# First gated FFN of a two-layer decoder: operands as three bf16 parts, down products inside the next block; operand loads of the first attention heads issued part by part

## The edit

The FFN's weights are converted from int32 to bf16 (exact up to 127) by one VectorE instruction, now placed before the cross attention. X is transposed block by block; ScalarE and VectorE split each transposed block, and each hidden tile, into three bf16 parts (high, middle, low), whose sum is the float32 value. Every float32 product becomes three bf16 products into the same PSUM bank. The down products of a block are placed behind gate and up of hidden tiles 2 and 3 of the next block, so that two sets of hidden buffers are used; the loops are unrolled. In the first attention the keys of heads 0 and 1 are loaded as soon as the keys' transposes are copied, then the queries of heads 0, 1 and 2 once all transposes are copied, then the keys of head 2, and the wait for the pads comes behind these loads (TensorE still waits for them). In the second 16-head attention the keys of three heads are loaded after 8 of the 16 operand blocks, their queries after 12.

```diff
--- before.py
+++ after.py
@@ -216,12 +216,21 @@
         qt0 = [at(21632 + i * 256, 256).rearrange("p (k q) -> p k q", k=KD) for i in range(2)]
         smx = at(22144, 16)
 
-        wg = at(23000, KD * F0).rearrange("p (k n) -> p k n", k=KD)
-        wu = at(24536, KD * F0).rearrange("p (k n) -> p k n", k=KD)
-        wd = at(26072, M0 * D).rearrange("p (m n) -> p m n", m=M0)
         w_ff0 = at(23000, 4608)
-        hT0 = at(0, M0 * 512).rearrange("p (m s) -> p m s", m=M0)
-        sg = [at(3072 + i * 512, 512) for i in range(2)]
+        wb = at(27608, 2304).bitcast(BF16)
+        wg = wb[:, 0:KD * F0].rearrange("p (k n) -> p k n", k=KD)
+        wu = wb[:, KD * F0:2 * KD * F0].rearrange("p (k n) -> p k n", k=KD)
+        wd = wb[:, 2 * KD * F0:].rearrange("p (m n) -> p m n", m=M0)
+        x_half = XT[:, :, :].rearrange("p k s -> p (k s)")
+        x3 = [x_half[:, 0:S].bitcast(BF16).rearrange("p (k s) -> p k s", k=KD),
+              x_half[:, S:2 * S].bitcast(BF16).rearrange("p (k s) -> p k s", k=KD),
+              at(19720, S).bitcast(BF16).rearrange("p (k s) -> p k s", k=KD)]
+        h3 = [[at(off + 1536 * p_, 1536).bitcast(BF16).rearrange("p (m s) -> p m s", m=M0) for p_ in range(3)]
+              for off in (0, 29912)]
+        hval = [at(13192 + i * 512, 512) for i in range(2)]
+        hrest = [at(14216 + i * 512, 512) for i in range(2)]
+        xrest = [at(15240 + i * 512, 512) for i in range(2)]
+        sg = [at(16264 + i * 512, 512) for i in range(2)]
 
         wqT = at(5000, HP * D).rearrange("p (h n) -> p h n", h=HP)
         wkT = at(7048, HP * D).rearrange("p (h n) -> p h n", h=HP)
@@ -284,7 +293,7 @@
             ld_op1_0 ld_op1_1 ld_op1_2 ld_nm1_0 ld_nm1_1 ld_nm1_2
             yi_ready lnroot lnvar lnstat normed
             sc_ready sc_used msk_read s_ready px_ready
-            sg_ready h_ready gu_ready
+            w_conv sg_ready h_ready gu_ready xr_done xm_done xl_done hh_done hr_done hm_done hl_done
             kf_full kf_ready ks_acc xk_step xk_copied qf_full qf_ready ks_full ksb_ready kv_full kv_ready
             den_full den_read rden_ready kvo_full kvo_copied bc_full bc_used ot_full ot_copied add_full add_done
             pj_zero xq_ready w1abs w1tot slab_ready yb_ready hb_ready hi_ready
@@ -347,9 +356,6 @@
                     sp_.dma_start(y, x).then_inc(A["ld_nm"][h % NB], 16)
 
             def operands(A, keys_of):
-                for h in range(NB):
-                    load_queries(A, h)
-                    keys_of(h)
                 load_maxima(A, 0)
                 for h in range(H):
                     if h + 1 < H:
@@ -368,8 +374,15 @@
                 g = DH * (h % 8)
                 load_keys(S1, h, [FK[n][g:g + DH, h // 8, :] for n in range(3)], CP)
 
+            RA.emptied(sp_, "qk0", 3)
+            keys0(0)
+            keys0(1)
+            RA.all_emptied(sp_, "qk0")
+            load_queries(S0, 0)
+            load_queries(S0, 1)
+            load_queries(S0, 2)
+            keys0(2)
             sp_.wait_ge(s["pads"], 13)
-            RA.all_emptied(sp_, "qk0")
             operands(S0, keys0)
 
             sp_.wait_ge(s["yi_ready"], 1)
@@ -401,9 +414,12 @@
                     x = kmt[32 * b:32 * b + CT, :]
                     y = bass.AP(tensor=row.tensor, offset=row.offset + 32 * b, ap=[[pitch, 1], [128, CT], [1, 32]])
                     sp_.dma_start(y, x).then_inc(s["km_loaded"], 16)
-            sp_.wait_ge(s["km_loaded"], 16 * 4 * NB)
-
-            sp_.wait_ge(s["low_done"], 5 + 16)
+            sp_.wait_ge(s["low_done"], 5 + 8)
+            for h in range(NB):
+                keys1(h)
+            sp_.wait_ge(s["low_done"], 5 + 12)
+            for h in range(NB):
+                load_queries(S1, h)
             operands(S1, keys1)
 
             RD.all_emptied(sp_, "v1")
@@ -646,26 +662,55 @@
 
 
 
-            pe.wait_ge(s["gu_ready"], 1)
-            transpose_tiles("xT1", X, normed=T)
+            def ff0_transposes(i):
+                for k in range(KD):
+                    o = RA.to_fill(pe, "xT1", 2 * i + k)
+                    if i:
+                        pe.wait_ge(s["xr_done"], 2 * i + k - 1)
+                    for q in range(4):
+                        if k == 0:
+                            pe.wait_ge(s["normed"], T + 4 * i + q + 1)
+                        last = pe.transpose(o[:, P * q:P * q + P], X[:, 4 * i + q, P * k:P * k + P], identf[:, :])
+                    last.then_inc(RA.full, 1)
+
+            def gate_up(i, m):
+
+                e = M0 * i + m
+                if e >= 2:
+                    pe.wait_ge(s["gu_ready"], e - 1)
+                for w, o in ((wg, bank[4 + 2 * (m % 2)]), (wu, bank[5 + 2 * (m % 2)])):
+                    for k in range(KD):
+                        for n in range(3):
+                            last = pe.matmul(o, w[:, k, P * m:P * m + P], x3[n][:, k, 512 * i:512 * i + 512],
+                                             start=k == 0 and n == 0, stop=k == KD - 1 and n == 2)
+                last.then_inc(s["h_ready"], 1)
+
+            def ff0_down(i, half):
+
+                pe.wait_ge(s["hl_done"], M0 * i + M0)
+                for q in (2 * half, 2 * half + 1):
+                    o = RD.to_fill(pe, "down", 4 * i + q)
+                    for m in range(M0):
+                        for n in range(3):
+                            last = pe.matmul(o[:, 0:D], h3[i % 2][n][:, m, P * q:P * q + P], wd[:, m, :],
+                                             start=m == 0 and n == 0, stop=m == M0 - 1 and n == 2)
+                    last.then_inc(RD.full, 1)
+
+            pe.wait_ge(s["w_conv"], 1)
+            ff0_transposes(0)
+            for i in range(4):
+
+                pe.wait_ge(s["xl_done"], 2 * i + 2)
+                for m in range(M0):
+                    gate_up(i, m)
+                    if m == 0 and i < 3:
+                        ff0_transposes(i + 1)
+                    if m in (2, 3) and i:
+                        ff0_down(i - 1, m - 2)
             RA.all_emptied(pe, "xT1")
-            with pe.Fori(0, 4) as i:
-                for m in range(M0):
-
-                    pe.wait_ge(s["gu_ready"], i * M0 + max(m, 1))
-                    for w, o in ((wg, bank[4 + 2 * (m % 2)]), (wu, bank[5 + 2 * (m % 2)])):
-                        for k in range(KD):
-                            last = pe.matmul(o, w[:, k, P * m:P * m + P], XT[:, k, bass.ts(i, 512)],
-                                             start=k == 0, stop=k == KD - 1)
-                    last.then_inc(s["h_ready"], 1)
-
-                pe.wait_ge(s["gu_ready"], i * M0 + M0 + 1)
-                for q in range(4):
-                    o = RD.to_fill(pe, "down", 4 * i + q, q % 2)
-                    for m in range(M0):
-                        last = pe.matmul(o[:, 0:D], hT0[:, m, P * q:P * q + P], wd[:, m, :],
-                                         start=m == 0, stop=m == M0 - 1)
-                    last.then_inc(RD.full, 1)
+            pe.wait_ge(s["xr_done"], 8)
+            ff0_down(3, 0)
+            ff0_down(3, 1)
 
 
             pe.wait_ge(s["ld_lin"], 112)
@@ -1069,13 +1114,50 @@
                         act.activation(pT[u][0:rows_, 4 * g:4 * g + n, :].rearrange("p j q -> p (j q)"),
                                        b[0:rows_, 0:P * n], ACT.Copy).then_inc(RA.free, 1)
             root(2)
-            copy_transposed("xT1", XT)
-            with act.Fori(0, 4) as i:
-                for m in range(M0):
-
-                    act.wait_ge(s["h_ready"], i * M0 + m + 1)
-                    act.activation(sg[m % 2], bank[4 + 2 * (m % 2)], ACT.Silu,
+
+            def x_high(n):
+                i, k = n // 2, n % 2
+                b = RA.to_empty(act, "xT1", n)
+                act.activation(x3[0][:, k, 512 * i:512 * i + 512], b, ACT.Copy).then_inc(RA.free, 1)
+
+            def x_middle(n):
+                i, k = n // 2, n % 2
+                act.wait_ge(s["xr_done"], n + 1)
+                act.activation(x3[1][:, k, 512 * i:512 * i + 512], xrest[n % 2], ACT.Copy).then_inc(s["xm_done"], 1)
+
+            def h_high(e):
+
+                i, m = e // M0, e % M0
+                act.wait_ge(s["gu_ready"], e + 1)
+                if i >= 2:
+                    act.wait_ge(RD.full, RD.start["down"] + 4 * (i - 1))
+                act.activation(h3[i % 2][0][:, m, :], hval[e % 2], ACT.Copy).then_inc(s["hh_done"], 1)
+
+            def h_middle(e):
+                i, m = e // M0, e % M0
+                act.wait_ge(s["hr_done"], e + 1)
+                act.activation(h3[i % 2][1][:, m, :], hrest[e % 2], ACT.Copy).then_inc(s["hm_done"], 1)
+
+            for n in range(2):
+                x_high(n)
+            for n in range(2):
+                x_middle(n)
+            for e in range(4 * M0 + 2):
+                i, m = e // M0, e % M0
+                if e < 4 * M0:
+
+                    act.wait_ge(s["h_ready"], e + 1)
```

(91 more changed lines are left out.)

## What the kernel has to compute

```python
x = _layernorm(x + _L0_attn_ref(x, ...))            # 16 heads, causal, ternary weights
x = _layernorm(x + _L0_xattn_ref(x, ctx_1024, ...)) # one head of 256 over 1601 keys
x = _layernorm(x + _L0_ffn_ref(x, w_gate, w_up, w_down))
x = _layernorm(x + _L1_attn_ref(x, ...))            # linear attention
x = _layernorm(x + _L1_xattn_ref(x, ctx_1024, ...)) # 16 heads over 1601 keys
x = _layernorm(x + _L1_ffn_ref(x, ...))

def _L0_ffn_ref(x, w_gate, w_up, w_down):           # int32 weights, -127 to 127
    wg, wu, wd = (w.astype(x.dtype) * (1.0 / 127.0) for w in (w_gate, w_up, w_down))
    gate = jnp.einsum('bsd,hd->bsh', x, wg)         # 256 -> 768
    up = jnp.einsum('bsd,hd->bsh', x, wu)
    h = jax.nn.silu(gate) * up
    return jnp.einsum('bsh,dh->bsd', h, wd)         # 768 -> 256
```

## Baseline

| | |
|---|---|
| time, median of 3 runs | 2296.51 us (2295.44 to 2299.6) |
| time of the profiled execution | 2295.32 us |
| its span | 2293.5 us |
| busy in the span: PE / VectorE / ScalarE | 1907.5 / 1462.0 / 1052.5 us |
| first FFN, first gate product to last down product (958.8 to 1089.8 us) | 131.0 us: PE busy 124.99, VectorE 29.39, ScalarE 19.16; granted clock 1.00 |
| last operand of the first attention copied (ScalarE, L1033) | 113.06 us |
| first product of the first attention | 125.67 us |
| bf16 transposes at 86.3 to 88.3 us | granted clock 0.50 |
| second 16-head attention: keys' and queries' loads begin / its first product | 1418.81 us / 1429.64 us, just after the last value tile was taken (L1616) |

### One profiled run, no edit

How to read it: one execution, slowest core, us unless ns; L and a number is a source line. 1 busy time by engine, 2 the same in 40 slices (tenths; PEclk the granted TensorE clock), 3 DMA queues, 4 the chain that set the end, 5 groups by cost and what they waited for, 6 DMA issues and landing times.

```text
span 2293.5 us, 67209 instructions
## 1 busy us (share of the span) xinstructions
PE 1907.5 (83%) x30476; PEld 1171.3 (51%) x30476; DVE 1462.0 (64%) x2013; ACT 1052.5 (46%) x1856; POOL 66.1 (3%) x43
## 2 busy tenths in 40 slices
PE   2258888888859999799999977699999999993696
PEld 1225555555426666455445434255555555551696
DVE  5757777777455555322213545788888787866697
ACT  3416666666722222211100013277777777783342
POOL 1000000000000000000230020000000000000000
PEclk8559999999969999899999998699999999996898
DMA  3021111111011111200000001001010101010000
GB/s 124 1 43 31 31 30 28 27 27 30 3 70 44 57 57 43 83 0 0 0 0 1 0 1 23 17 16 28 16 28 16 28 15 28 16 49 1 1 0 37
DMA packets 24042, 60.33 MB, mean 26 GB/s; under 512 B 13416, under 2 KB 13928, under 8 KB 22888
## 3 DMA queue, kind: packets, MB, share of 16 engines
q1 hardware_dynamic: 23784, 56.38, 10.2%
HBM read 29.99 MB, written 2.10 MB: 14 GB/s over the span
## 4 chain that ended last, share of the span: by engine, by line
PE 60%; DVE 25%; ACT 6%; issue 3%; DMA 2%; SPq 2%; DVEq 1%; POOL 0%; ACTq 0%
DVE mxp L1372 14%; PE ps L469 11%; PE ps L490 7%; PE ps L506 6%; ACT arena L1000 4%; PE ps L603 4%; PE ps L625 4%; PE ps L921 4%; PE ps L658 4%; PE ps L797 2%; PE ps L734 2%; PE ps L699 2%; PE ps L708 2%; PE ps L666 2%; SPq L347 2%
## 5 line engine op out<-in xcount | busy, mean ns | idle before, releaser
L1372 DVE TENSOR_REDUCE mxp<-ps 128x1 f32<-128x1024 f32 (+4 forms) x896 | 817.1, 953 | 229.8 <-PE ps L469 110.2
L1000 ACT ACTIVATE arena<-ps 128x512 f32<-128x512 f32 x1472 | 789.7, 568 | 366.0 <-PE ps L490 238.3
L490 PE MATMUL ps<-arena 99*32 99x512 bf16 (+3 forms) x5888 | 556.8, 369 | 37.0 <-DMA arena<-arena 27.0
L506 PE MATMUL ps<-arena 128*32 128x128 f32 (+3 forms) x11776 | 555.8, 265 | 0.1
L469 PE MATMUL ps<-arena 97*32 97x512 bf16 (+4 forms) x6656 | 462.0, 352 | 99.4 <-DVE mxp L1372 84.7
L506 PEld LDWEIGHTS ps<-arena 128*32 128x32 f32 x11776 | 314.5, 110 | 168.8 <-ACT arena L1000 0.8
L469 PEld LDWEIGHTS ps<-arena 97*32 97x32 bf16 x6656 | 149.9, 97 | 246.9 <-DVE mxp L1372 174.3
L490 PEld LDWEIGHTS ps<-arena 99*32 99x32 bf16 x5888 | 153.2, 94 | 120.4 <-ACT arena L1000 49.2
L603 PE MATMUL ps<-arena 128*128 128x512 f32 (+1 forms) x256 | 92.1, 512 | 7.8 <-DVE X L1471 5.8
L625 PE MATMUL ps<-arena 128*128 128x256 f32 (+1 forms) x416 | 92.7, 380 | 1.6 <-ACT arena L1069 1.6
L921 PE MATMUL ps<-arena 128*128 128x128 f32 x768 | 91.9, 277 | 0.1
(11 more groups left out here) (209 smaller groups left out, 1905.4 us busy)
## 6 DMA issues: line engine op xcount, KB each, us to landing
arena<-arena SPq DMA_DIRECT2D x288, 64.0 KB, 2.4
arena<-in_mask SPq DMA_DIRECT2D x16, 800.5 KB, 4.3
arena<-arena SPq DMA_DIRECT2D x96, 52.0 KB, 2.2
arena<-in_w_lin SPq DMA_DIRECT2D x1, 4096.0 KB, 12.3
arena<-in_w_ff SPq DMA_DIRECT2D x1, 2304.0 KB, 8.6
X<-in_x SPq DMA_DIRECT2D x1, 2048.0 KB, 7.8
arena<-arena SPq DMA_DIRECT2D x128, 2.0 KB
out_x<-X SPq DMA_DIRECT2D x1, 2048.0 KB, 6.3
```

What stands on the lines that cost most here:

```text
L490: last = pe.matmul(o[G * g:G * g + G, lo:QC], KT[h % NB][0:KROWS, P * j + G * g:P * j + G * g + G], QT[h % NB][0:KROWS, c * QC + lo:c * QC ...
L506: last = pe.matmul(o[G * g:G * g + G, P * c + G * b0:P * c + P], V[h % 2][:, j, :], Pr[u % 4].rearrange("p (b g i) -> p b g i", b=4, g=4)[ ...
L1000: act.activation(Pr[u % 4][:, lo:QC], SU[u % 2][:, lo:QC], ACT.Exp, scale=A["scale"]).then_inc(A["pr"], 1)
L1372: dve.tensor_reduce(mxp[:, t, a0 // 1024:a0 // 1024 + 1], o[:, 0:w], AX.X, ALU.max).then_inc(RW.free, 1)
```

## A guess before measuring

The prediction took TensorE to set the time in the first FFN, where the change acts most. Gains of 25 + 7 + 7 less 1.4, about 37.5 us, gave 2259 us, 8 times in 10 between 2250 and 2271.

## Measured

Faster: a run takes 1.8% less time than it did.

The changed kernel takes 2256.61 us (median of 4 runs, 2253.18 to 2257.14), the kernel before 2295.98 us beside it: ratio 0.9823, interval 0.9806 to 0.984, 39.4 us less. The profiled executions have spans of 2255.3 and 2293.5 us.

What follows compares the result with a forecast made beforehand.

Steps and rivals of the forecast that it cites:

- the FFN's products and waits: First FFN, first gate to last down product: 131 us becomes about 106, a gain of 25 us.
- The passes: First FFN: 288 bf16 products of 512 columns and 288 of 256 take about 94 us instead of 125.7.
- The waits at the blocks' ends: First FFN: TensorE's four waits for VectorE before each down series, 6.0 us in sum, go.
- The small terms: First FFN: transposes in the stream about 5 us, one wait for the last split about 5, lower clock at first about 2.
- The start: Layer norm's end to the FFN's first product: splitting ends near 952 instead of 958.8, a gain of 7 us.
- The conversion placed earlier: The cast of the FFN's weights, placed earlier, costs about 1.4 us.
- VectorE does not set the pace: First FFN, each hidden tile: VectorE's three steps take 2.1 us against TensorE's 2.6, so it should not set the pace.
- The first attention: Queries of head 0 land near 118.7 us instead of 125.67, a gain of 7 us.
- The second 16-head attention: It waits for value tiles, not loads, so the new load order gains nothing there.
- The way to a slower kernel: Short waits keep the FFN's clock at 0.50: 94 us become 188, time about 2353 us; slower given 0.03.

## Afterwards

### Why the prediction was right

The prediction summed 25 us from the FFN's products and waits, 7 from its earlier start and 7 from the first attention's loads, less 1.4 for the conversion of the weights placed earlier: 37.5 us, 2259 us. Measured were 39.4 us, 2256.61 us. The main cause is TensorE's work in the first FFN: three bf16 passes instead of float32's four, kept free of waits by placing the down products in the next block. From the first gate product to the next stage it takes 106.4 us instead of 131.0. Neither half does this by itself, as kernels with only one of them show:

| first FFN, us from first gate product to next stage | down in own block | down in next block |
|---|---|---|
| float32 | 131.0 (before) | 130.0 |
| three bf16 parts | 128.0 | 106.4 (changed) |

In the kernel before all transposes lie ahead of the stage and no product runs at half clock; in the other three, three groups of eight transposes lie inside the stage (2.6 us) and it starts at the lower clock (2.4 us in the changed kernel).

- **The passes.** The prediction put 94 us of bf16 products in place of 125.7 of float32. In the steady part 24 products of 512 columns took 5.18 us (952.65 to 957.83), 0.216 us each, and 18 of 256 columns 1.96, 0.109 each: 288 of both make 93.5 us. The Trainium skill, "TensorE: Matmul & The Clock Gate", section "Wait — 56ns, not 53.3ns?", states 215.7 ns from start to start for 512 columns at full clock; the trace agrees with 0.216 us. With four bf16 products instead of three in every place (the low part twice) the kernel took 2287.9 us, 31.3 more, where 96 x (0.216 + 0.109) is 31.2. So the pace is that of the passes.
- **The waits at the blocks' ends.** The four waits of 1.5 us for the last hidden tile went, as forecast, but the prediction did not say that they would have grown without the new place of the down products. With bf16 parts and the down products right behind their own block TensorE waited four times, 21.4 us in sum, where float32 had waited 6.0: the split puts two VectorE and two ScalarE steps more between a product and its use. Each such end cost some 7.3 us, the wait and the half clock behind it, and the kernel took 2278.8 us.
- **The small terms.** The six groups of four transposes inside the stream were put at 5 us; eight take 0.87 us, so all six take 2.6 us. The low clock at the start was put at 2 us: 12 products needed 5.0 us (946.7 to 951.7) instead of 2.6, so 2.4. The single wait for the last hidden tile was put at 5 us and is 5.0. Missed was what follows it: the granted clock is 0.50 in the next 4.0 us, and the first 18 down products take 4.0 instead of 2.0 us. The transposes were put 2.4 us too high, and the 2.0 us of half clock behind the wait were left out, so the two nearly cancel by luck: the stage was forecast at 106 us and took 106.4. The terms as measured (93.5, 2.6, 2.4, 5.0 and 2.0 us) add up to 105.5; the 0.9 us left were not traced.
- **The start.** From the first normalised tile to the first gate product 7 us less were forecast, 7.7 measured (15.6 to 7.9). Gone from this stretch are the conversion of the weights (2.55 us of VectorE) and the transposes of the other three blocks. The four VectorE steps of the first split were put at 3.5 us behind the layer norm's end and took 2.7 (944.00 to 946.67). With float32 operands in the same order the stretch takes 3.45 us, so the split of the first block costs 4.5 of the 7.9 us.
- **The conversion placed earlier** takes 2.55 us on VectorE and delays the cross attention's first scores by 1.1 us; 1.4 were forecast.
- **VectorE does not set the pace.** The prediction took this from 2.1 us of VectorE against 2.6 of TensorE for a hidden tile, and left out VectorE's split of X and its additions of the down tiles; with them VectorE is busy for 16.9 us of a block's 24.6. One more VectorE step of 0.68 us for each hidden tile, 16.4 us in all, made the kernel 3.4 us slower, so it holds, with little room.
- **The first attention.** 7 us were forecast. The first product came 6.5 us earlier in the changed kernel (119.13 instead of 125.67), and the new place of the loads alone made the kernel 7.5 us faster. The queries of head 0 are issued when the last transposed operand is copied, at 113.36 us and no longer after the pads at 116.21 (2.85 us), and the first product no longer waits for six key DMAs issued behind them (3.75 us), as these left from 84.38 us on. The two sum to 6.6 us; no run separates them. The second 16-head attention starts 0.4 us behind its last value tile in both kernels and gained nothing, as forecast: with the loads alone changed, the scores' waits for DMAs in both attentions stayed at 27 us.
- **The way to a slower kernel,** a clock held at half through the FFN, did not come about: 1.00 was granted for the 85.7 us of the steady part, where TensorE was busy for 85.1. The half clock came at both ends, where TensorE had stood for 5.5 and 5.0 us, and cost 2.4 and 2.0 us. At the start it was there before: the eight transposes ahead of that stand already ran at 0.50.

The measured steps (24.6, 7.7 and 6.5 us, less 1.1) sum to 37.7 us, the spans differ by 38.2; the half microsecond left is within what spans of the changed kernel differ by (2251.3 to 2255.3).

### What to carry to other kernels

Where TensorE is full of float32 products and one operand is exact in bf16, splitting the other into three bf16 parts saved a quarter of the product time here (93.5 us for 125.7), provided that the split is not waited for: the same products without the reordering gained 3 of 25 us. Move the products that use a split tile behind work that does not need it, and count a wait of some 5 us ahead of TensorE as the wait and 1.4 to 2.8 us of half clock behind it, as at the five such ends measured here. Check next how much room the splitting engine has left, since here it was 16.9 busy of 24.6 us for each block.

### What the runs showed of the hardware

The half clock after a stand of 5.0 to 5.5 us is short, and not equally long. In the changed kernel the granted clock was 0.50 in the 4.0 us after the stand and 1.00 in the next 5.8 us. In the kernel with three bf16 parts whose down products stay behind their own block it was 0.55 in the first 4.0 us after the first stand and then 1.00, but after the third stand 0.50 in the first 4.0 us and 0.54 in the next 2.0. After the waits of 1.5 us in the kernel before, the clock stayed at 1.00 for the whole stage (131 us). Four bf16 passes cost what a float32 product costs: 4 x 0.216 = 0.86 us against 0.87 us (24 float32 products of 512 columns in 20.86 us in the kernel before). The Trainium skill, "FP8 and Floating Point Precision", section "TensorE Precision Notes", states four passes for true float32; the trace agrees by that ratio.
